# Turning the masked product through the three gate banks

**Profiler page.** One profiled execution on the slowest core, in us unless ns is written; L12 is line 12 of the kernel. 1 busy time (PEld: TensorE's weight loads), 2 busy tenths in 40 slices (PEclk: granted clock), 3 DMA queues, 4 the chain that ended last, 5 costly groups with the idle time before them and its releaser, 6 DMA issues.

```text
span 588.7 us, 8705 instructions
## 1 busy us (share of the span) xinstructions
PE 547.2 (93%) x3096; PEld 440.4 (75%) x3096; DVE 383.5 (65%) x910; ACT 244.2 (41%) x445; POOL 106.4 (18%) x272
## 2 busy tenths in 40 slices
PE   5999999999999999798999999999999999999875
PEld 4888485867667675668788897887978879787753
DVE  3665756473747465745566677966778767888754
ACT  4586343517162534342434444334443343545420
POOL 6021120202020110013211030210312102222031
PEclk9999999999999999899999999999999999999988
DMA  8917000000000000343100001000000000000000
GB/s 257 344 49 250 1 1 1 0 1 1 1 0 2 0 1 0 109 163 54 37 0 2 1 2 36 19 1 18 2 1 19 1 18 2 1 19 6 14 1 36
DMA packets 15309, 21.64 MB, mean 37 GB/s; under 512 B 4952, under 2 KB 5464, under 8 KB 15264
## 3 DMA queue, kind: packets, MB, share of 16 engines
q1 hardware_dynamic: 15104, 21.06, 10.9%
q0 software_dynamic: 160, 0.01, 0.1%
HBM read 18.96 MB, written 2.10 MB: 36 GB/s over the span
## 4 chain that ended last, share of the span: by engine, by line
PE 75%; DVE 16%; ACT 3%; issue 3%; DMA 2%; POOL 0%; DVEq 0%; SPq 0%; POOLq 0%; ACTq 0%
PE ps L590 13%; PE ps L592 12%; PE ps L591 12%; PE ps L679 12%; PE ps L841 6%; PE ps L817 5%; PE ps L604 4%; PE ps L827 4%; DVE smax L1383 2%; DMA stage<-in_L_attn_w_gate 2%; DVE stage L1392 2%; PE ps L672 2%; PE ps L789 1%; ACT work L1022 1%; PE ps L806 1%
## 5 line engine op out<-in xcount | busy, mean ns | idle before, releaser
L590 PE MATMUL ps<-wsplit,xsplit 128*128 128x512 f32 (+1 forms) x288 | 116.6, 405 | 3.4 <-DVE xsplit L1570 3.4
L592 PE MATMUL ps<-wsplit,xsplit 128*128 128x512 f32 (+1 forms) x288 | 109.3, 380 | 0.0
L591 PE MATMUL ps<-wsplit,xsplit 128*128 128x512 f32 (+1 forms) x288 | 109.0, 378 | 0.0
L1091 ACT ACTIVATE stage<-stage 128x512 f32<-128x512 f32 x64 | 40.4, 631 | 118.5 <-DVE stage L1392 118.3
L679 PE MATMUL ps<-wdT,work 128*128 128x512 f32 (+1 forms) x176 | 79.7, 599 | 0.1
L817 PE MATMUL ps<-wdT 128*128 128x256 f32 x256 | 66.8, 383 | 0.4 <-POOL wdT L520 0.4
L590 PEld LDWEIGHTS ps<-wsplit,xsplit 128*128 128x128 f32 x288 | 54.6, 189 | 15.4 <-DVE xsplit L1570 5.2
L591 PEld LDWEIGHTS ps<-wsplit,xsplit 128*128 128x128 f32 x288 | 54.7, 190 | 10.0 <-issue 1.4
L592 PEld LDWEIGHTS ps<-wsplit,xsplit 128*128 128x128 f32 x288 | 54.3, 189 | 9.8
L1022 ACT ACTIVATE work<-ps 128x512 f32<-128x512 f32 (+1 forms) x96 | 50.5, 541 | 25.6 <-PE ps L672 15.9
L679 PEld LDWEIGHTS ps<-wdT,work 128*128 128x128 f32 (+1 forms) x176 | 32.3, 192 | 35.3 <-issue 33.5
(11 more groups left out here) (162 smaller groups left out, 929.2 us busy)
## 6 DMA issues: line engine op xcount, KB each, us to landing
stage<-in_L_attn_w_gate SPq DMA_DIRECT2D x2, 1024.0 KB, 5.6
work<-in_L_attn_w_up SPq DMA_DIRECT2D x2, 1024.0 KB, 14.3
stage<-in_L_attn_w_down SPq DMA_DIRECT2D x2, 1024.0 KB, 13.6
work<-in_ctx SPq DMA_DIRECT2D x8, 256.0 KB, 2.9
out<-work SPq DMA_DIRECT2D x8, 256.0 KB, 2.0
stage<-in_L_xattn_Wk SPq DMA_DIRECT2D x1, 1024.0 KB, 5.5
stage<-in_L_xattn_Wv SPq DMA_DIRECT2D x1, 1024.0 KB
xs<-in_x SPq DMA_DIRECT2D x1, 1024.0 KB, 6.2
```

The lines of the kernel that those rows point to most:

```text
L590: mm(dst, a[1], b[0], start=first, stop=False)
L591: mm(dst, a[0], b[1], start=False, stop=False)
L592: return mm(dst, a[0], b[0], start=False, stop=last)
L1091: nc.scalar.activation(pr[g % 2], sub[g % 2], ACT.Exp).then_inc(sm["exp_done"], 1)
```

**Timings so far.**

| what | before |
|---|---|
| median of three runs | 594.79 us |
| profiled execution, its own time | 590.49 us |
| profiled execution, span | 588.7 us |
| TensorE matmul busy | 547.2 us (93%) |
| VectorE busy | 383.5 us (65%) |
| ScalarE busy | 244.2 us (41%) |
| GpSimd busy | 106.4 us (18%) |
| down product (L679), 176 matmuls | 79.7 us busy, 0.1 us idle before |
| TensorE's share of the chain that ended last | 75% |

**Reference program.**

```python
# x: (16, 64, 512); w_gate, w_up: (1376, 512); w_down: (512, 1376)
s = silu(einsum('bsh,ih->bsi', x, w_gate))
k = int(0.5 * I)                                  # I = 1376
_, idx = top_k(-abs(s), k)                        # the k smallest of each row
s = s with the entries idx set to 0
s = s * einsum('bsh,ih->bsi', x, w_up)            # the masked product
y = einsum('bsi,hi->bsh', s, w_down)              # the down product
x = layernorm(x + y)
...                                               # cross-attention, experts
```

**Modification.** For every tile but the last, group g of the transposes goes to gate bank g, so each group has a bank of its own. TensorE first waits until silu of tile t + 1 has read those banks; the waits that guard M0 move behind the transposes. The down product waits at chunks 0, 4 and 8 for the copy of the group that begins there. The last tile keeps the banks M1, M0 and M1 and their waits. ScalarE's copies read from the same banks as the transposes wrote.

```diff
--- before.py
+++ after.py
@@ -214,6 +214,11 @@
         up_ps = ps[:, 3:6, :].rearrange("p b n -> p (b n)")
         M0, M1 = ps[:, 6, :], ps[:, 7, :]
         flag_ps = ps[0:1, 7, 0:1]
+
+        def turned_bank(t, g):
+
+            return (M1, M0, M1)[g] if t == NT - 1 else ps[:, g, :]
+
         score_ps = [ps[:, 0, :], ps[:, 1, :]]
         ptr_ps = [ps[:, 2, :], ps[:, 3, :]]
         av_ps = ps[:, 4, :]
@@ -653,17 +658,15 @@
 
             def h_turn_down(t, beside=()):
 
-                if t >= 1:
-                    pe.wait_ge(sm["hT_done"], 3 * t)
+                if t + 1 < NT:
+                    pe.wait_ge(sm["silu_done"], t + 2)
                 pe.wait_ge(sm["masked"], t + 1)
                 for g in range(3):
-                    bank = M1 if g % 2 == 0 else M0
-                    if g == 1:
-
-                        pe.wait_ge(sm["xT_lo"], min(t + 3, NT))
-                        if t >= NT - 2:
-                            pe.wait_ge(sm["y1_done"], t)
-                    if g == 2:
+                    bank = turned_bank(t, g)
+                    if t == NT - 1 and g == 1:
+                        pe.wait_ge(sm["xT_lo"], NT)
+                        pe.wait_ge(sm["y1_done"], t)
+                    if t == NT - 1 and g == 2:
                         pe.wait_ge(sm["hT_done"], 3 * t + 1)
                     n = min(4, IC - 4 * g)
                     for r in range(n):
@@ -671,11 +674,15 @@
                         m = min(P, I - i0)
                         ins = nc.tensor.transpose(bank[0:m, r * P:(r + 1) * P], prod[t % 2][:, i0:i0 + m], ident[:])
                     ins.then_inc(sm["hT_mm"], 1)
-                pe.wait_ge(sm["hT_done"], 3 * t + 2)
+                pe.wait_ge(sm["xT_lo"], min(t + 3, NT))
+                if t >= 1:
+                    pe.wait_ge(sm["y1_done"], t)
+                if t == NT - 1:
+                    pe.wait_ge(sm["hT_done"], 3 * t + 2)
                 for c in range(IC):
                     m = min(P, I - c * P)
-                    if c == 8:
-                        pe.wait_ge(sm["hT_done"], 3 * t + 3)
+                    if c % 4 == 0:
+                        pe.wait_ge(sm["hT_done"], 3 * t + c // 4 + 1)
                     ins = mm(M0[:, :], hT[0:m, c, :], wdT[0:m, c, :], start=(c == 0), stop=(c == IC - 1))
                     if beside:
                         beside[c]()
```

**Estimate beforehand.** The prediction took TensorE to set the first layer's pace, its run broken by each tile's hand-over to ScalarE. It summed 0.61 + 5 x 0.48 = 3.0 us, so 594.79 - 3.0 = 591.8 us, range 590.4 to 593.2.

**Outcome.** About level: a run takes 0.46% less time than it did.

Over 22 runs each the changed kernel takes 590.98 us in the median (587.61 to 592.9) against 593.82 us (590.49 to 596.23). The ratio is 0.9954 with a 95% interval of 0.9939 to 0.9968: 0.46% faster, or 2.7 us by the ratio.

What follows compares the result with a forecast made beforehand.

Steps and rivals of the forecast that it cites:

- What bounds the stretch: First layer: TensorE sets the pace with matmuls back to back, and VectorE waits for it, 1.39 us ahead of the mask.
- That both halves are needed: Each tile: group 2 is turned during the first copy, and the down product may start at that copy's end, 0.48 us earlier.
- Tile 0, sized at 0.61: Tile 0: the down product's wait for the second copy, 0.61 us long, goes.
- Tiles 1 to 5, sized at 0.48 each: Tiles 1 to 5, alike: the down product starts at 197.19 instead of 197.67 us in tile 5, 0.48 us earlier.
- Tile 6, "gives nothing": End of tile 6: ScalarE's copies, counts, search and mask set it; half a microsecond gained only lengthens TensorE's 3.48 us wait.
- run back to back either way: Tile 6: ScalarE's copies follow each other without gaps before and after the change, the last at 224.40 us.
- The clock, as the way to slower: After the wait ahead of tile 7: clock at 0.50 for 12 us more, cost 6, time 597.8 us; slower had chance 0.05.

**Why the prediction was right in the sum and wrong in some of its terms.**

The forecast was 591.8 us, 3.0 us less than 594.79, the median of three runs; measured were 590.98 against 593.82, 2.8 us less by the medians of 22 runs each, and 2.96 in the traces from tile 0's first transpose to tile 7's. **The main cause is that TensorE no longer waits out ScalarE's second copy in each tile.** With a bank for each group the transposes run through during the first copy, and with a wait for each group the down product starts soon after that copy ends: 1.38 us after the tile's first transpose instead of 1.78. TensorE sets the pace there, so that tiles 1 to 5 become 0.39 to 0.43 us shorter each.

- **What bounds the stretch**, TensorE and not VectorE, was read rightly: VectorE still waits for TensorE ahead of the mask (1.25 us, 1.39 before), so TensorE's gain in tiles 0 to 5 was not given back.
- **That both halves are needed.** With the three banks alone, and the down product still waiting for the second copy, the stretch from tile 0 to tile 7 shrank by 0.13 us; with the group waits alone, and groups 0 and 2 still in one bank, by 1.47; with both by 2.96. The prediction had both in one chain, and that chain held.
- **Tile 0, sized at 0.61** for the wait for the second copy, gave 0.56 from its first transpose on. The change adds a wait ahead of that transpose, for the silu of tile 1, and the sum had no term for it: the time between the end of the mask and the transposes grew from 0.04 to 0.14 us. Counted from the end of the mask the whole stretch gained 2.87 us and not 2.96.
- **Tiles 1 to 5, sized at 0.48 each**, gave 0.41 on average. The step that failed is that the down product may start when the first copy ends. The change also puts two guards between the last transpose and the down product: the one for VectorE's low part of x, which stood between groups 0 and 1, and the one for the sum that read bank 6, which the kernel before waits for in tiles 6 and 7 alone. Both are met by then, but with them put ahead of the transposes the down product started 0.09 us sooner (1.29 against 1.38 us), and a tile became 0.06 us shorter. That makes 1.78 - 1.29 = 0.49 us, about the 0.48 that the prediction counted on. The guards were in the diff, and the sum had no term for them. One guard cost as much as two: with the three banks alone and the old wait of the down product, the down product started 0.14 us after the second copy in tile 0, behind one guard, and 0.14 us in tile 4, behind two; in tile 0 of the kernel before, with none there, it started 0.04 us after it. The Trainium skill, in "Advanced Engine Details and Errata", section "Miscellaneous Facts", gives 50 to 100 ns for reading a semaphore's value from a sequencer; an estimate by that, if a met wait is such a reading, is 0.05 to 0.10 us for one guard and 0.10 to 0.20 for two. The 0.10 measured behind one agrees with it, and the 0.09 to 0.10 behind two lies at or under its lower end; the measurement decides.
- **Tile 6, "gives nothing"**, gave 0.36. This step was wrong: it took ScalarE's copies to "run back to back either way". They did not. Before, the third group was turned only after the first copy had ended, and the four copies took 1.78 us; with a bank for each group their input is there, and they take 1.52. The counts, the search and the mask of tile 7 hang on their end. With tile 6 alone put back to the old banks the copies took 1.78 us again and the interval from tile 6's transposes to tile 7's grew by 0.27 us, from 20.08 to 20.35. The other 0.09 of the 0.36 came in every kernel of this study with tile 7's transposes behind one wait where the kernel before has two (the mask, and a copy of tile 6 long done); the time from the end of the mask to them fell from 0.14 to 0.04 us. That the second wait is its cause is borne out at tile 0, where the change adds one and that time grew by the same 0.10; no run changes that wait alone.
- **The misses cancel.** Tiles 1 to 5 were put 0.36 too high (2.40 against 2.04), tile 6 0.36 too low, tile 0 0.05 too high, and the 0.09 of the added wait was left out: 3.01 was forecast, and 2.87 came from the end of tile 0's mask on. The total agreed by luck more than by its parts.
- **The clock, as the way to slower**: TensorE's wait ahead of tile 7 was to grow by half a microsecond, and half clock behind it was to last 12 us longer at a cost of 6. The wait grew only from 3.48 to 3.55, as the mask itself came sooner. Half clock did last longer in the one profiled execution, at a cost of 1.2 us, as told below, yet the median fell.

Why the profiled execution of after is 1.6 us longer than that of before: TensorE reached tile 0's transposes 1.78 us later (62.21 against 60.43), of which 0.09 us are the added wait and 1.69 lie ahead of all changed instructions; it then gained 2.96; and from tile 7's first transpose to the end it took 348.5 us against 345.7, 2.8 more (590.3 - 241.79 and 588.7 - 242.97). The late start shows in the second set of 16 weight transposes, which the change doesn't touch. TensorE's timeline there, before:

```profile
...
11.85 1.97 PE L604 MATMUL ps<-ident,stage 128*128 128x128 f32 x16 [1.24 <-DMA stage<-in_L_attn_w_gate]
...
```

and after:

```profile
...
11.80 3.67 PE L609 MATMUL ps<-ident,stage 128*128 128x128 f32 x16 [1.29 <-DMA stage<-in_L_attn_w_gate]
...
```

The same work took 3.67 us instead of 1.97, 0.23 a transpose instead of 0.12; that is much as tile 7's eleven, at a granted clock of 0.50, against tile 5's (2.71 and 1.36 us). But the granted clock of 11.8 to 15.4 us is 1.00 in both, so a lower clock is not shown to be the cause. In the profiled executions of the four kernels of the experiments the same work took 1.97 us three times and 3.63 once, and nothing ties it to the change. The part after tile 7's start is told in the last section.

**What to carry to other kernels.**

A hand-over between two engines is a chain of small waits, and taking one out only moves the time to the next: count how long after its first instruction the consumer starts, and remove the waits up to there together. The engine off the critical path gains from its input being ready in a row, too, and where it heads the chain at the end of a stage that gain counts in full. A guard that is long met is not free: where the engine then waits for something else, it started 0.09 to 0.10 us later for having a guard ahead of that wait, at tile 0's transposes as well, where it waited for the mask anyway. So keep one wait alone at such a place, and put the guards ahead of work that the engine reaches without a gap; there, ahead of the transposes, two of them cost 0.03 us a tile at most.

**What the runs showed of the hardware.**

- A guard met long before made TensorE start 0.09 to 0.10 us later behind the wait that followed it, and two did so no more than one. From the end of the second copy to the down product it took 0.04 us with no guard (tile 0 of the kernel before) and 0.14 with one or two (tiles 0 and 4 with the banks alone). From the end of the mask to the transposes it took 0.04 with the mask's wait alone and 0.14 with one more (tiles 0 and 7, before and after, each the other way round). Where TensorE's own work still ran up to the guards, as behind the late transposes with the group waits alone, no such gap shows.
- ScalarE copied four tiles in 1.52 us where they were ready in a row, and in 1.78 where the third waited for its input, so a wait of TensorE's between its groups (0.25 us) shows again on the engine that it waits for.
- Around TensorE's wait of some 3.5 us ahead of tile 7 the granted clock fell to half (1.2 instead of 2.4 GHz), for a stretch that differed between executions. In the profiled execution of before it stood at 0.50 from 243 to 246 us. The stretches at its two sides, with their length, busy time of the five engines (PE, PEld, DVE, ACT, POOL), granted clock, DMA share and GB/s:

```profile
...
240.00:243.00 3.00, 0.03 (x1) 0.06 (x1) 2.08 (x5) 0.00 (x1) 0.79 (x2) 1.00 0.99 314
...
246.00:250.00 4.00, 4.00 (x21) 2.64 (x21) 1.56 (x3) 1.04 (x4) 0.00 (x0) 0.95 0.02 4
...
```

After, in the profiled execution, it fell sooner, while TensorE still waited (0.81 from 240 to 241 us), and stayed longer:

```profile
...
240.00:243.00 3.00, 1.21 (x6) 1.21 (x7) 2.91 (x4) 0.05 (x1) 0.14 (x1) 0.60 0.81 272
...
243.00:246.00 3.00, 2.85 (x9) 1.67 (x8) 2.79 (x5) 1.69 (x4) 0.00 (x0) 0.50 0.06 23
...
246.00:250.00 4.00, 4.00 (x20) 2.82 (x19) 0.69 (x1) 0.81 (x2) 0.00 (x0) 0.82 0.01 4
...
```

From tile 7's first transpose to the second pair of its down matmuls TensorE took 6.05 us (241.79 to 247.84) against 4.85 (242.97 to 247.82). So of the 2.96 us that had been gained 1.2 were lost at once in this execution; the rest of the 2.8 us fell in the last 35 us of the span, where the granted clock from 560 to 570 us was 0.83 after and 1.00 before. Over all runs the change is faster at either clock: at a mean clock below 0.986 the medians are 595.06 us before (16 of the 29 runs beside the experiments) and 591.30 after (17 of 22), at 0.99 and above 592.16 (11 runs) and 589.30 (3 runs). Whether the change makes the longer stretch at half clock more frequent stays open.
